# Graph network kernel: the last P and Q stores on ScalarE's queue, the first block of the order split in two steps

### What does this kernel compute?

```python
# end of the second network
out = x_all @ fusion_W + fusion_b
x = _layernorm(x + out / jnp.maximum(jnp.linalg.norm(out, axis=1, keepdims=True), 1e-12))
# third network
ef = jnp.concatenate([x[row], x[col], edge_attr], axis=-1)
h = ef @ W1 + b1
mu = jnp.mean(h, axis=0)
var = jnp.mean((h - mu) ** 2, axis=0)
h = jax.nn.relu((h - mu) * jax.lax.rsqrt(var + BN_EPS) * gamma + beta)
msgs = h @ W2 + b2
sums = jax.ops.segment_sum(msgs, row, num_segments=n_nodes)
out = sums / (counts + 1.0)[:, None] + x
```

### What does the change do?

The last six groups' stores of P and Q are issued by ScalarE, right behind its own copy of Q, and no longer by SyncE. The split of the order's first block is divided: its indices are picked after VectorE's last P addition instead of ahead of the last group's normalisation, and the three parts of the attributes are formed at the start of `edge_hidden`. The stores of `t_low` and `t_attr` for this block are issued by SyncE there instead of by GpSimd at the end of `after_rgcn`. The later blocks are split as before.

```diff
--- before.py
+++ after.py
@@ -1773,17 +1773,13 @@
                 load(c)
                 if c >= AHEAD:
                     store(c - AHEAD)
-            for c in range(len(fours) - AHEAD, len(fours)):
-                if c == len(fours) - AHEAD:
-                    order.load_when(sp, records)
-                store(c)
+            order.load_when(sp, records)
             for k in range(2):
                 sp.wait_ge(stored[k], 32 * ((len(fours) + 1 - k) // 2))
 
         @block.gpsimd
         def _(pool):
             records.write_rest(pool)
-            order.store(pool, 0)
 
         @block.scalar
         def _(act):
@@ -1807,6 +1803,11 @@
                     act.wait_ge(stored[c % 2], 32 * (c // 2))
                 nc.scalar.copy(pq[:, c % 2, 0:count(c), C:2 * C], ps[c % 2][:, 0:count(c), C:2 * C]).then_inc(q_taken, 1)
 
+            def store_last(c):
+                act.dma_start(rows_of_tiles(m.t_p, fours[c], C), pq[:, c % 2, 0:count(c), 0:C]).then_inc(stored[c % 2], 16)
+                act.wait_ge(q_taken, c + 1)
+                act.dma_start(rows_of_tiles(m.t_q, fours[c], C), pq[:, c % 2, 0:count(c), C:2 * C]).then_inc(stored[c % 2], 16)
+
             lengths(0)
             for c in range(len(fours)):
                 if c + 1 < len(fours):
@@ -1815,8 +1816,11 @@
                 keep(c)
                 if c >= 2:
                     take_q(c - 2)
-            take_q(last_four - 1)
-            take_q(last_four)
+                    if c - 2 >= len(fours) - AHEAD:
+                        store_last(c - 2)
+            for c in (last_four - 1, last_four):
+                take_q(c)
+                store_last(c)
 
         @block.vector
         def _(dve):
@@ -1861,14 +1865,13 @@
                     complete(c + 2)
                 if c + 1 < len(fours):
                     join(c + 1)
-                if c == last_four:
-                    order.split(nc, dve, 0)
                 add(c)
                 b.apply(dve, c, out[:, c % 2], m.x[:, fours[c][0]:fours[c][-1] + 1, :])
                 if c >= 2:
                     take_p(c - 2)
             take_p(last_four - 1)
             take_p(last_four)
+            order.pick(nc, dve, 0)
 
         @block.tensor
         def _(pe):
@@ -1958,6 +1961,7 @@
                     store(it, h)
 
             sp.dma_start(w1c[:], m.t_w1c).then_inc(w_in, 16)
+            order.store(sp, 0)
             order.wait_stored(sp, 0)
             for h in range(2):
                 load(0, h)
@@ -2018,6 +2022,7 @@
                         nc.vector.tensor_scalar(hot[:, q, e], rows, m.column[:], 0.0, ALU.is_equal, ALU.add,
                                                 accum_out=m.of_source[:, bass.ds(it * U + q * QU + k, 1)]).then_inc(hot_ready[q], 1)
 
+            order.part_attributes(nc, dve, 0)
             nc.vector.memset(m.of_source[:], 0.0).then_inc(cleared, 1)
             dve.wait_ge(cleared, 1)
             for b in range(EB - 1):
@@ -2501,11 +2506,10 @@
                              self.parts[:, b % 2, of_edge, k]).then_inc(kept, 16)
 
     def split(self, nc, dve, b):
-        def link(instruction):
-            self.count += 1
-            instruction.then_inc(self.steps, 1)
-            dve.wait_ge(self.steps, self.count)
-
+        self.pick(nc, dve, b)
+        self.part_attributes(nc, dve, b)
+
+    def pick(self, nc, dve, b):
         tiles = slice(b * P, (b + 1) * P)
         dve.wait_ge(self.loaded[b % 2], 32 * (b // 2 + 1))
         if b >= 2:
@@ -2514,6 +2518,13 @@
         nc.vector.tensor_copy(self.m.low[:, tiles], self.by_edge[b % 2][:, :, 0]).then_inc(self.picked[b % 2], 1)
         nc.vector.tensor_copy(self.m.dst[:, tiles], self.by_edge[b % 2][:, :, 1]).then_inc(self.picked[b % 2], 1)
         nc.vector.tensor_copy(self.rest, self.by_tile[b % 2][:, :, 2:4].rearrange("t p k -> t k p")).then_inc(self.picked[b % 2], 1)
+
+    def part_attributes(self, nc, dve, b):
+        def link(instruction):
+            self.count += 1
+            instruction.then_inc(self.steps, 1)
+            dve.wait_ge(self.steps, self.count)
+
         dve.wait_ge(self.picked[b % 2], 4 * (b // 2 + 1))
         for k in range(3):
             nc.vector.tensor_copy(self.parts[:, b % 2, k], self.rest).then_inc(self.parted, 1)
```

### Where does the old version spend its time?

The page is one execution under the profiler, slowest core; times in us unless marked ns, Lnnn a source line. Parts: engine busy times, 40 slices in busy tenths (PEclk is TensorE's granted clock), DMA queues, the critical chain, the costliest instruction groups (busy, mean ns, idle before and its releaser), DMA issues. The chain is left out here.

```text
span 11291.9 us, 135050 instructions
## 1 busy us (share of the span) xinstructions
PE 5780.6 (51%) x30105; PEld 4841.3 (43%) x30105; DVE 4723.1 (42%) x16306; ACT 1133.8 (10%) x2570; POOL 6814.7 (60%) x7484
## 2 busy tenths in 40 slices
PE   5555333334555544291777764344355556963333
PEld 4555323334554422161777733333244445833332
DVE  6666333333444401185666623333311213833334
ACT  0000000000000001180000000000122223820000
POOL 5666666665666654507666646666566665836665
PEclk6666555556666666555999975555666667975555
DMA  2111121112333311001666621111356655531111
GB/s 77 45 45 45 24 58 46 46 46 76 90 90 90 88 36 48 1 7 49 186 186 186 185 90 46 46 45 46 70 154 158 159 153 143 159 112 46 46 46 47
DMA packets 666146, 935.82 MB, mean 83 GB/s; under 512 B 276164, under 2 KB 445164, under 8 KB 665500
## 3 DMA queue, kind: packets, MB, share of 16 engines
q0 software_dynamic: 271328, 605.65, 20.2%
q1 hardware_dynamic: 295136, 324.43, 9.4%
q10 hardware_dynamic: 99548, 4.42, 0.7%
HBM read 790.93 MB, written 143.03 MB: 83 GB/s over the span
## 5 line engine op out<-in xcount | busy, mean ns | idle before, releaser
L556 PE MATMUL sage_windows<-sage_hot,sage_message 128*128 128x128 f32 x4992 | 1082.9, 394 | 1345.2 <-DVE sage_hot L388 595.5
L556 PE MATMUL block_windows<-block_hot,block_message 128*128 128x128 f32 x3328 | 943.1, 417 | 1292.2 <-DVE third_acc L476 429.6
L556 PEld LDWEIGHTS sage_windows<-sage_hot,sage_message 128*128 128x128 f32 x4992 | 972.9, 293 | 1455.5 <-issue 805.3
L556 PEld LDWEIGHTS block_windows<-block_hot,block_message 128*128 128x128 f32 x3328 | 762.0, 300 | 1419.7 <-issue 805.4
L1988 POOL DMA_INDIRECT eh_message<-t_q,all_position x880 | 833.2, 947 | 521.4 <-issue 243.4
L374 POOL DMA_INDIRECT block_message<-t_rel,all_src x832 | 790.2, 950 | 573.5 <-issue 210.4
L476 DVE TENSOR_TENSOR first_acc<-first_acc,sage_windows 128x128 f32 (+1 forms) x1664 | 590.9, 355 | 1179.0 <-remote 634.5
L374 POOL DMA_INDIRECT rgcn_message<-t_rel,all_src x832 | 789.6, 949 | 475.8 <-issue 204.0
L374 POOL DMA_INDIRECT gat_message<-t_h,all_src x832 | 790.3, 950 | 461.4 <-remote 202.8
L556 PE MATMUL gat_windows<-gat_hot,gat_message 128*128 128x128 f32 x6656 | 900.8, 292 | 327.9 <-issue 216.5
L374 POOL DMA_INDIRECT sage_message<-t_s,all_src x832 | 789.8, 949 | 460.4 <-issue 196.0
(11 more groups left out here) (429 smaller groups left out, 10362.0 us busy)
## 6 DMA issues: line engine op xcount, KB each, us to landing
eh_window<-t_p SPq DMA_DIRECT2D x880, 64.0 KB
t_hidden<-eh_hidden SPq DMA_DIRECT2D x110, 512.0 KB
sc_rows<-t_hidden SPq DMA_DIRECT2D x110, 512.0 KB, 3.5
eh_low_rows<-t_low SPq DMA_DIRECT2D x110, 256.0 KB
t_rel<-n_h SPq DMA_DIRECT2D x49, 512.0 KB, 2.6
eh_message<-t_q,all_position POOLq DMA_INDIRECT x880
block_message<-in_x,all_src POOLq DMA_INDIRECT x832
sage_message<-t_x,all_src POOLq DMA_INDIRECT x832
```

Source lines behind the costliest of these rows:

```text
L556: last = nc.tensor.matmul(ps[k][:, b, :], message[u][:, f:f + P], hot[:, u, j * P:(j + 1) * P], start=(j == 0), stop=(j == heads - 1))
```

### How long did it take before?

| what | value |
|---|---|
| time, median of 3 runs | 9339.45 us (9335.27 to 9340.03) |
| profiled execution, its span | 11291.9 us |
| PE, DVE, ACT, POOL busy | 51%, 42%, 10%, 60% of the span |
| gathers of Q in `edge_hidden`, x880 | 833.2 us busy on POOL, 947 ns each |
| DMA mean over the span | 83 GB/s |

### What was expected?

The prediction took VectorE to set the pace at the handover to the edge network. A 1.5 us gain in the tail and a 3.5 us loss from later loads summed to +2 us: 9341.5 us, within 9328 to 9353.

### What happened to the run time?

Change in run time: -0.19%.

The changed kernel takes 9320.16 us (median of 20 runs, 9316.89 to 9325.69) against 9338.19 us for the kernel before (20 runs): a ratio of 0.9981, 95% interval 0.9975 to 0.9987, or 18.0 us less (12 to 23). 9341.5 us had been forecast, within 9328 to 9353.

What follows compares the result with a forecast made beforehand.

Steps and rivals of the forecast that it cites:

- VectorE's rows set the pace at the seam: Handover from fused output to edge network, about 60 us: VectorE paces it, its four-tile groups following without long gaps.
- nobody waited for the P store held 7.45 us behind the order's load: SyncE's queue at the handover: moving the P store that stood 7.45 us behind the order's loads frees no waiting engine.
- the tail gives 1.5 us: End of the fused output: taking the 3.4 us split out of VectorE's last group gains an estimated 1.5 us.
- The picking, thought hidden behind the landing of the last store: End of the fused output: picking the indices, about 1 us, costs nothing while the last store lands.
- the edge network's first load goes out some 10 us later in its stage: Edge network's start: SyncE waits about 2.5 us for the parting and issues thirteen stores, delaying its first load some 10 us.
- two thirds of that come back, a loss of 3.5 us: Edge network: two thirds of the first load's some 10 us delay is regained, leaving a loss of 3.5 us.
- the early loads stood before full queues: Edge network's start: full queues held up the old issue of the second half's windows 13.29 us, until 8153.66.
- The way named for the other side: Handover and edge network: early loads only queued, all 10 us return, tail gives 3.4 us: 9336 us; no separate chance given.

### Why was the prediction wrong: the seam waits for GpSimd's scatters, not for VectorE's rows?

The main cause: between GpSimd's last record scatter and the edge network's first gather of Q, GpSimd too, lay 37.7 us before and lie 17.9 us after. (The seam is where the fused output ends and the edge network begins. The scatters write the edges' sorted records, the "order", whose first block is loaded, split and stored at the seam.) The order can be loaded only when the scatters are done; the load is issued 1.2 us behind the end of the last one before and 2.0 us after, and takes 12.2 us after the change. (No run moved the scatters themselves; that the load waits for them is read from the code and from these 1.2 and 2.0 us.) Before, the last groups' rows, the split, GpSimd's thirteen stores and a long exit all came behind that load; the change leaves only 0.93 us of picking and an exit of 1.2 us there.

What the first gather gains is kept, because the gathers set the pace of the edge network: 880 of them follow each other at 1.25 us, in both kernels almost without a gap. These lines give their durations in ns, and the starts of the first and the last one in us, for the kernel before and the kernel after:

```profile
L1988 POOL DMA_INDIRECT eh_message<-t_q,all_position x880: 940/944/1108, 6571.8 to 7670.0; - x176
```
```profile
L1992 POOL DMA_INDIRECT eh_message<-t_q,all_position x880: 938/944/1135, 6555.7 to 7656.3; - x176
```

Counted from the last scatter, the first gather comes 19.8 us earlier and the last one 17.4, and the kernel takes 18.0 us less (12 to 23). The seven kernels measured, the two and five that have a part of the change or put it elsewhere, bear this out: first gathers at 37.7, 36.3, 36.1, 29.0, 26.9, 26.0 and 17.9 us go with medians of 9338.2, 9336.7, 9336.3, 9330.6, 9327.6, 9327.5 and 9320.2 us.

Point by point:

- **That VectorE's rows set the pace at the seam** is the step that failed, and the time came out 21.3 us below the forecast by it. In the profiled execution that it was read from the rows did come last, the last addition of P 69.9 us behind the last scatter. But that execution took 11291.9 us where the kernel takes 9338. In an execution of 9329.6 us the same kernel's VectorE stands still for 39.85 us ahead of the tenth group's addition of P, and that wait goes back to GpSimd's scatters. The warning stood on the page of the profile: a span 21% above the time, with GpSimd as busy in microseconds as in a normal one.
- **That nobody waited for the P store held 7.45 us behind the order's load** was wrong for the same reason. VectorE waits for just that pair of stores: SyncE issues them behind the load, for which it waits on the scatters, and the P store's issue then takes 9.58 us. With ScalarE storing, the P stores' issues take 0.36 to 0.51 us each, and all lie ahead of the load. The Trainium skill (DMA: Bandwidth & Descriptors, Issuing engines are not separate DMA queues) says that issuing from several engines saves only the time on the sequencer, usually a small one. The issue itself is as short here; what made the wait of 39.85 us is that SyncE's sequencer stood waiting for the scatters ahead of the stores. Yet the move to ScalarE alone gained nothing (a ratio of 0.9999), as VectorE then waited 37.44 us at the split.
- **That the tail gives 1.5 us** was the term of the sum that was mis-sized: the seam gave 19.8 us. The picking, thought hidden behind the landing of the last store, stands on the path behind the load, with 0.93 us. The gain needs all its parts, since two chains of equal length ran behind the load. In the kernel before, the last Q store is issued by 6561.58 and GpSimd's last store by 6561.79 (in the execution of 9329.6 us). With the stores on ScalarE alone the ratio was 0.9999; with the split behind the rows but whole, and GpSimd's stores kept at the stage's end, 0.9999 again. With the split in two alone, and the stores of P and Q left on SyncE, it was 0.9994 (0.9985 to 1.0003). With everything but the pick's place changed it was 0.9990, and that place was worth 7.4 us of time, 8.1 at the seam.
- **The exit of the stage** was taken as fixed and was no term of the sum. It is not fixed. Behind GpSimd's stores the next stage began 9.4 us after the last was issued (three kernels); with SyncE's or ScalarE's stores last, 1.4 to 2.5 us (three kernels). In the first three an instruction of GpSimd's sequencer at the end of the stage (DRAIN in the trace) takes 9.6 us and ends 1.5 us ahead of the next stage; in the others, and after the change, it takes 6.8 us right behind the last scatter, while the order is loaded, and holds nobody up. With the whole split behind the rows and only the storing engine changed, 9336.7 us became 9327.6.
- **That the edge network's first load goes out some 10 us later in its stage and two thirds of that come back, a loss of 3.5 us,** was nearly right in size, but not for the reason given. The load went out 12.4 us later (0.4 us behind the stage's start before, 12.8 after). The reason given was that the early loads stood before full queues, as the issue of eight windows of P had taken 13.29 us. In the execution of 9329.6 us these issues take 4.07 and 4.13 us for the first two sets of windows, and 4.01 and 3.98 after the change, so nothing held them up there. The lateness comes back because GpSimd gathers on meanwhile, sixteen gathers deep; only the seventeenth waits, 2.43 us, for TensorE to take the first ones. An iteration's hidden rows are formed in four quarters. When the first quarter was taken, 7.9 us of the seam's 19.8 were missing; at the ninth, the first of the third iteration, 2.7.

The gather that waits, kernel after:

```profile
6577.99 0.94 POOL L1992 DMA_INDIRECT eh_message<-t_q,all_position  x1 [2.43 <-PE eh_ps L2051]
```

Timelines of ScalarE, the ninth quarter, the kernel before and the kernel after:

```profile
6623.56 0.60 ACT L1997 ACTIVATE eh_hidden<-eh_ps 128x512 f32<-128x512 f32 x1 [6.41 <-PE eh_ps L2046]
```
```profile
6610.06 0.60 ACT L2001 ACTIVATE eh_hidden<-eh_ps 128x512 f32<-128x512 f32 x1 [6.62 <-PE eh_ps L2051]
```

From the last scatter (6534.12 and 6537.78) that is 89.44 and 72.28 us. At the stage's last quarter the two profiles differ by 14.4 us, and at their ends by 9.4. These two stretches vary from one profile to the next without regard to the change: in the seven kernels the last quarter was taken 24.8 to 28.0 us after the last gather, and from there to the end passed 1634.8 to 1641.5 us.

- **The way named for the other side**, that the early loads were only queueing and the tail gives its 3.4 us, forecast 9336 us. Most of the 10 us did come back, but by the gathers' head start and not by queues; its second half missed the wait.

Why the first profiled execution of the kernel before took so much longer stays open. Its trace shows where the rows fell behind: between its first two additions of P lie 45.6 us (8001.5 to 8047.1), against 6.3 us in the execution of 9329.6 us, and ScalarE stands still for 43.82 us of that with no wait that the profile shows. The scatters went on at 1.28 us each meanwhile, against 1.27.

```profile
8043.17 0.59 ACT L1801 COPY n_x_t<-n_ps_t 128x512 f32<-128x512 f32 x1 [43.82 <-issue]
```

### What carries over to other kernels?

Set the profiled span beside the timed runs before reading who waits for whom: where two engines race to a seam, an execution that is a fifth longer can show the other one last. Find the engine that paces the next stage: here each microsecond that GpSimd's gathers began earlier was worth some 0.9 us of the kernel's time (18.0 for 19.8). At the end of a stage follow every chain behind the last arriving input, and count on a gain only if all that are equally long are cut; what does not need that input goes ahead of it, on a queue that does not wait for it, and what the next stage can hide goes there.

### What did the runs show of the hardware?

A stage that ends in thirteen stores issued by GpSimd (32 KB each, landing 1.7 to 1.8 us after issue where nothing else was being moved) is left 9.4 us after the last of them is issued, with all transfer queues idle for some 8 us of that; the same stores from SyncE leave 1.4 us. The Trainium skill (Perfetto Trace Analysis, DMA Instruction — SWDGE (GPSIMD)) says that the profiled end of a transfer issued by GpSimd is when its descriptors are written, not when the data has landed. The landing of 1.8 us here is far too short to make up the difference. The time passes in GpSimd's sequencer, in the DRAIN at the end of the stage: 9.58 us behind these stores, 6.82 us where the last that GpSimd issued were the scatters. What it does in that time stays open.

The order's two loads of 256 KB, one of them read in pieces of four floats, took 12.2 us from issue to the end of VectorE's wait, an estimate of 43 GB/s from these numbers. A store of 256 KB that follows them on the same queue took 9.58 us to issue, where the later stores of P took 0.35 to 0.57 us.
